# Share sets built from turned members, two stores on another queue, two context tiles earlier, and 16 unread matmuls in front of an inversion

**Profiler page.** The page is one execution under the profiler, slowest core; times in us unless marked ns, Lnnn a source line. Parts: engine busy times, 40 slices in busy tenths (PEclk is TensorE's granted clock), DMA queues, the critical chain, the costliest instruction groups (busy, mean ns, idle before and its releaser), DMA issues.

```text
span 645.1 us, 7589 instructions
## 1 busy us (share of the span) xinstructions
PE 491.1 (76%) x1994; PEld 258.3 (40%) x2006; DVE 304.5 (47%) x1518; ACT 245.3 (38%) x458; POOL 247.2 (38%) x231
## 2 busy tenths in 40 slices
PE   3899997668600000655899989999999999999994
PEld 3554335445400000323445444445444445444441
DVE  6888974999998885899864220000000000000000
ACT  3675576554500000284286722223322223322221
POOL 4002903000000000005534265676675677666852
PEclk9899999786655555685899999999999999999998
DMA  8912425960016001373796955877786797778874
GB/s 282 376 39 83 142 58 143 264 169 10 2 23 238 1 1 28 134 301 115 260 256 173 338 132 100 161 135 134 133 156 120 139 162 138 128 139 152 149 115 63
DMA packets 55595, 91.76 MB, mean 142 GB/s; under 512 B 19263, under 2 KB 19263, under 8 KB 55395
## 3 DMA queue, kind: packets, MB, share of 16 engines
q0 software_dynamic: 18560, 45.10, 37.0%
q1 hardware_dynamic: 32000, 36.93, 17.8%
q10 hardware_dynamic: 4995, 9.25, 4.6%
HBM read 50.05 MB, written 41.21 MB: 141 GB/s over the span
## 4 chain that ended last, share of the span: by engine, by line
PE 58%; DVE 31%; issue 3%; ACT 3%; DMA 3%; POOL 0%; SPq 0%; ACTq 0%; DVEq 0%
PE psum L1676 39%; PE psum L1449 8%; DVE met L873 5%; PE psum L1661 5%; DVE waves L796 4%; DVE tokens L876 3%; DVE tokens L811 2%; PE psum L1425 2%; DVE shf L787 2%; DVE tokens L938 2%; DVE tokens L799 2%; PE psum L1603 1%; DVE tokens L790 1%; DVE stage L724 1%; DVE waves L786 1%
## 5 line engine op out<-in xcount | busy, mean ns | idle before, releaser
L1676 PE MATMUL psum<-big,tokens 128*128 x624 | 283.2, 597 | 0.0
L1676 PEld LDWEIGHTS psum<-big,tokens 128*128 128x128 f32 x624 | 113.6, 192 | 114.0 <-issue 114.0
L631 POOL DMA_INDIRECT tokens<-x_rows,gather_ids x78 | 84.3, 1080 | 44.4 <-issue 17.1
L644 POOL DMA_INDIRECT out_dram<-work,add_ids x40 | 63.4, 1586 | 54.3 <-DMA out_dram<-work,add_ids 19.2
L644 POOL DMA_INDIRECT out_dram<-prow,add_ids x38 | 63.0, 1658 | 45.6 <-DMA out_dram<-work,add_ids 14.9
L651 POOL DMA_DIRECT2D out_dram<-tokens x4 | 3.4, 858 | 168.8 <-DVE tokens L938 168.8
L1369 ACT ACTIVATE work<-psum,tile_shares 128x512 f32<-128x512 f32 x40 | 27.4, 686 | 106.5 <-PE psum L1676 95.5
L1369 ACT ACTIVATE prow<-psum,tile_shares 128x512 f32<-128x512 f32 x38 | 26.0, 685 | 92.1 <-PE psum L1676 92.1
L1449 PE MATMUL psum<-big,aT 128*80 128x512 f32 (+1 forms) x128 | 60.3, 601 | 0.0
L1335 ACT ACTIVATE stage<-tokens,nm 128x512 f32<-128x512 f32 x32 | 21.5, 710 | 95.1 <-DVE tokens L938 95.1
L1661 PEld LDWEIGHTS psum<-ident,tokens 128*128 128x128 f32 x312 | 39.2, 143 | 45.0 <-issue 40.7
(11 more groups left out here) (321 smaller groups left out, 625.3 us busy)
## 6 DMA issues: line engine op xcount, KB each, us to landing
tokens<-in_x_dram SPq DMA_DIRECT2D x16, 1024.0 KB, 11.6
stage<-in_L_ffn_expert_w_dram ACTq DMA_DIRECT2D x8, 1024.0 KB, 7.5
x_rows<-stage SPq DMA_DIRECT2D x32, 256.0 KB, 2.5
out_dram<-tokens POOLq DMA_DIRECT2D x4, 1024.0 KB, 5.2
out_dram<-tokens SPq DMA_DIRECT2D x4, 1024.0 KB, 9.4
tokens<-dist_rows SPq DMA_DIRECT2D x52, 64.0 KB, 3.0
dist_rows<-work SPq DMA_DIRECT2D x16, 160.0 KB, 2.0
dist_rows<-prow SPq DMA_DIRECT2D x5, 256.0 KB, 11.0
```

Source lines behind the costliest of these rows:

```text
L631: pool.indirect_dma_start(out=xin[:, n % UX, :], out_offset=None, in_=x2_d[b][:, :], in_offset=bass.IndirectOffsetOnAxis(ap=gids[:, b, j:j ...
L644: pool.indirect_dma_start(out=out_d.rearrange("b t c -> (b t) c"), in_=yout(n), in_offset=None, out_offset=bass.IndirectOffsetOnAxis(ap=ai ...
L1676: ins = nc.tensor.matmul(psum[:, UP + n % UP, :], xinT[:, n % UX, c, :], expT[:, bass.ds(own, 1), c, :].rearrange("p o d -> p (o d)"), sta ...
```

**Timings so far.**

- runs: 646.87, 648.34, 648.29 us, median 648.29 us
- the profiled execution: 646.84 us, its span 645.1 us
- PE (TensorE) busy: 491.1 us, 76% of the span
- DVE (VectorE) busy: 304.5 us, 47%
- ACT (ScalarE) busy: 245.3 us, 38%
- POOL (GpSimd) busy: 247.2 us, 38%
- chain that ended last: PE 58%, DVE 31%, issue 3%, ACT 3%, DMA 3%
- PE line 1676 (`expert`): 624 matmuls, 283.2 us

**Computes.**

```python
def _align_one(small, large):
    R = _dtw_cost(_pairwise_euclidean(small, large))
    i_idx, j_idx, valid = _backtrack(R, T_small, T_large)
    contrib = small[i_idx] * valid[:, None]
    return zeros((T_large, d)).at[j_idx].add(contrib)

def _L0_ffn_ref(x, gate_w, expert_w):
    logits = xf @ gate_w.T
    w, sel = top_k(logits, 2)
    w = softmax(w, axis=1)
    w_full = zeros((n, 8)).at[arange(n)[:, None], sel].add(w)
    expert_out = einsum('nc,edc->ned', xf, expert_w)
    return einsum('ne,ned->nd', w_full, expert_out)

x = x + tanh(g_xattn[0]) * vmap(_align_one)(ctx_1024, _layernorm(x))
x = x + tanh(g_ffn[0]) * _L0_ffn_ref(_layernorm(x), gate_w, expert_w)
```

**Patch.**

1. `members_turned` (ScalarE) copies a batch's 0/1 member set into a second layout, slots outermost (`members_by_slot`); `lay_shares` then makes three products of 1248 elements, one for each piece, instead of one of 3744 elements that read the members with a stride.
2. The stores of token groups 2 and 3 move from the GpSimd queue to SyncE's, which issues them once the second gather has landed.
3. Context tiles 16 and 17 and the second half of batch 1's gate products go ahead of the first `turn`; `count(1)` goes behind expert tile 1.
4. On VectorE `ids(0)` and `scales(0)` go between the two halves of `cells(1, 0)`, and `shares_by_tile(0)` into `choose(1)`.
5. The `squares` of batch 1 are dealt out differently over the expert tiles.
6. 16 matmuls of 128x512 into PSUM bank 6, which nothing reads, stand in front of `invert(0)`.

```diff
+        def members_by_slot(b):
+            at = 24 if b == 0 else 8
+            rows = x[:, at:at + 8, :].rearrange("p t c -> p (t c)").bitcast(BF16)
+            return rows[:, SETS * JT * KT:(SETS + 1) * JT * KT].rearrange("p (i j) -> p i j", j=JT)
...
-        SQUARED = [[], [], [16, 17], [18, 19], [20, 21], [22, 23], [24, 25], [26, 27, 28], [29, 30, 31]]
+        SQUARED = [[], [], [16, 17], [18, 19], [20, 21, 22], [23, 24, 25], [26, 27], [28, 29, 30], [31]]
...
-        ALIGNED = [[16, 17], [18, 19], [20, 21, 22], [23, 24, 25], [26, 27, 28], [29, 30, 31]]
+        ALIGNED = [[], [18, 19], [20, 21, 22], [23, 24, 25], [26, 27, 28], [29, 30, 31]]
...
             for t in range(TB):
                 x2_out(t)
+            sp.wait_ge(s_xi[1], 16)
+            for g in (2, 3):
+                sp.dma_start(out_v[g], x[:, GT * g:GT * g + GT, :]).then_inc(s_out[g], 16)
             sp.wait_ge(s_invs, 1)
...
             for n in range(UX):
                 gather(n)
-            tokens_out(2)
-            tokens_out(3)
...
-            def cells(b, half):
+            def cells(b, half, between=lambda: None):
...
+                between()
                 for k, rows in enumerate((pmain, prest)):
...
-            def choose(b):
+            def choose(b, between=lambda: None):
...
+                        between()
                     else:
                         mark.then_inc(s_hot, 1)
...
-                member = sets[:, SETS - 1, 0:1, 0:1].rearrange("p j i -> p (j i)")
-                v.tensor_tensor(by_slot(sets), spread(member, [[1, KT], [0, PARTS], [KT, JT]]),
-                                spread(pieces[:, 0, 0:1], [[1, KT], [KT, PARTS], [0, JT]]),
-                                ALU.mult).then_inc(s_shareh, 1)
+                v.wait_ge(s_mem, b + 1)
+                for m in range(PARTS):
+                    ins = v.tensor_tensor(by_slot(sets)[:, :, m, :], members_by_slot(b),
+                                          spread(pieces[:, m, 0:1], [[1, KT], [0, JT]]), ALU.mult)
+                ins.then_inc(s_shareh, 1)
...
-            cells(1, 0)
-            ids(0)
-            scales(0)
+            cells(1, 0, lambda: (ids(0), scales(0)))
             cells(1, 1)
             lay_shares(0)
-            choose(1)
+            choose(1, lambda: shares_by_tile(0))
             for t in (16, 17):
                 add_context(t)
-            shares_by_tile(0)
             place_choices(1)
...
+            def members_turned(b):
+                act.wait_ge(s_oneh, b + 1)
+                nc.scalar.copy(members_by_slot(b), sets_of(b)[:, SETS - 1, :, :].rearrange("p j i -> p i j")).then_inc(s_mem, 1)
...
             root(0)
+            members_turned(0)
             shares(0)
...
                 copy_out(n)
+                if n == 5:
+                    members_turned(1)
...
                     rank(0)
+            for _ in range(16):
+                nc.tensor.matmul(psum[:, 6, :], onesq[:, :], pmain[:, 0, 0:GW], start=True, stop=True)
             invert(0)
...
             pe.wait_ge(s_x1, TB)
+            align(16)
+            align(17)
+            for t in range(TB + TB // 2, NT):
+                gated(t)
             turn(0)
...
                 expert(n, own)
                 if n == 0:
-                    for t in range(TB + TB // 2, NT):
-                        gated(t)
+                    invert_shares(0)
+                if n == 1:
+                    count(1)
                 if n == 5:
                     invert(1)
                 if n < len(ALIGNED):
                     for t in ALIGNED[n]:
                         align(t)
-                if n == 0:
-                    invert_shares(0)
-                    count(1)
```

More of the change, by code:

```diff
@@ L369, in flamingo_block @@
         s_shareh = sem("shares_laid")
+        s_mem = sem("members_turned")
         s_invs = sem("shares_inverted")
```

**Predicted.** The prediction took TensorE's stream of expert tiles to set the end after 295 us; terms of 2.0, 1.5, about 1, 1.7 and 3.07 us made 9.3 us together, giving 639.3 us, range 636.0 to 643.5 us.

**Outcome.** New time over old: 0.9887, so faster.

The changed kernel took 639.77 us, the median of four runs (638.7 to 643.31), against 647.75 us before: a ratio of 0.9887, with a 95% interval of 0.9845 to 0.993. The profiled execution took 640.57 us, its span 638.8 us, so the two traces differ by 6.3 us where the medians differ by 8.0 us.

A forecast was written before the change was run, and what follows sets the result against it.

The forecast's parts named there:

- From 380 us on TensorE is busy throughout, so what its stream gains before reaches the end one for one: TensorE's expert-tile stream sets the end after 295 us; time gained before 380 us was to shorten the kernel equally.
- 2.0 us of gates and context tiles go into an idle stretch in front of the first tile: Between expert 0's end and the share inversion: gates and context tiles 16 and 17 move before the first turn, 2.0 us.
- TensorE loses time to batch 0's share product: Between 300 and 378 us TensorE was said to lose time first to batch 0's share sets, then batch 1's.
- 2.5 us of waiting around the choices go: Before expert 1: the 1.5 us wait for batch 1's choices goes, plus about 1 us of gap after the count.
- 1.7 us by the clock in expert 1: Expert 1's eight matmuls drop from 5.29 us to the next tile's 3.60 us, if the clock no longer falls: 1.7 us.
- The 3.07 us wait for batch 1's product goes, by the shorter product and an earlier root, with ScalarE's squares dealt out in another way: On TensorE, the 3.07 us wait for batch 1's share product disappears, through the shorter product and the earlier root.
- Three products would take 2.4 us, 4 us if the broadcast operand runs slower: VectorE's 6.54 us share product becomes three of 1248 elements: 2.4 us from 0.81 us each, or 4 us.
- The 16 matmuls might keep the clock up for expert 0, counted as nothing: Unread matmuls during TensorE's wait for the pads: up to 0.9 us more at expert 0, left out of the sum.
- Slower if the stores hold back the first gathers: Two stores delay each of four gathers by 3 us: 12 us lost against 9 gained, about 651 us; slower: 0.05.
- the sum of 9.3 us: Total gain forecast on TensorE's stream from the gates and context tiles, choices, expert 1's clock and batch 1's product wait.

**Why the prediction was right.**

The forecast was 639.3 us, and 639.77 us was measured. The main cause is that TensorE's stream of expert tiles loses less time in two places. At its start, gates and context tiles fill an idle stretch, and the stream no longer stands still for batch 1's choices (1.47 us before); later it no longer waits for batch 1's share product (3.07 us before). Two parts of the change do this between them, TensorE's new list and the shorter share product. Putting back both gave 646.97 us, beside 647.99 us for the kernel before in the same runs; the old list alone gave 642.83 us, the old product alone 642.57 us. So by the medians each is worth some 3 us while the other stays, and together 7 of the 8 us. The other parts of the change together leave a ratio of 0.9974 (0.9953 to 0.9994). The intervals show that either part gains without the other (0.9886 to 0.9938 for the new list with the old product, 0.9897 to 0.9946 for the reverse) and that both together gain more than the rest of the change; that each adds to the other rests on medians and traces, as the changed kernel's own interval, 0.9845 to 0.993, overlaps those two.

The steps of the forecast, by the profile:

- *From 380 us on TensorE is busy throughout, so what its stream gains before reaches the end one for one.* It does: expert 11 starts 6.16 us earlier (371.44 for 377.60 us), and the span is 6.3 us shorter.
- *2.0 us of gates and context tiles go into an idle stretch in front of the first tile.* The first inversion of shares starts at 308.12 instead of 310.05 us, 1.93 us earlier. But the sum came about in another way: the stretch was not quite long enough, expert 0 starts 1.14 us later, and its matmuls are 0.93 us faster, 3.60 for 4.53 us.
- *TensorE loses time to batch 0's share product.* Not by a wait of its own: in the kernel before, the product ended at 308.03 us and the inversion started at 310.05 us with no idle time before it. VectorE's choices came behind the product, at 308.51 us. Only with the new list and the old product did TensorE wait for it, 0.80 us.
- *2.5 us of waiting around the choices go.* From the start of that inversion to the start of expert 1 the kernel before took 5.47 us, the changed one 2.47 us: 3.0 us, of which some 0.4 us is the count itself, now behind expert 1. The reason given was half wrong. The choices were to start 3 us sooner; they started 1.4 us sooner (VectorE's first reduction at 307.10 instead of 308.51 us), and TensorE counts them at 314.02 us, not before the old 313.68 us. It is the count's place behind expert 1 that lets TensorE work through that time: with the old list it stood 2.10 us idle in front of the count. The earlier start took both parts: with the old list the reduction waited 1.48 us for the gate products behind expert 0 and began at 309.61 us, with the old product it began at 309.79 us.
- *1.7 us by the clock in expert 1.* Its matmuls took 3.60 instead of 5.29 us; the granted clock was 0.72 over 315 to 321 us before, and 1.00 over 310 to 315 us in the changed kernel. With both parts undone they took 4.85 us, with either one undone 3.60 us, so neither part alone accounts for this term.
- *The 3.07 us wait for batch 1's product goes, by the shorter product and an earlier root, with ScalarE's squares dealt out in another way.* It is gone. The shorter product does it: 0.52 us of wait were left with the old list and the new product, 2.67 us with the old list, the old product and the new deal of the squares. That deal alone was thus not enough.
- *Three products would take 2.4 us, 4 us if the broadcast operand runs slower.* They took 4.20 us, 1.46 us each; 2.4 us was mis-sized. It cost nothing, as neither inversion waits for them. In the row it was taken from, both operands step from one element to the next. By the Trainium skill, "VectorE: DVE Perf Modes", section "What auto-detection actually checks", two results a cycle need every tensor to be 16-bit with a step of one; the share is one element read 39 times. The trace agrees: 1.46 us here, 0.81 us for 1248 elements with a step of one.
- *The 16 matmuls might keep the clock up for expert 0, counted as nothing.* Rightly so. Expert 0 took 3.69 us without them. It took 5.64 us with them and the old list: over 295 to 305 us the granted clock then was 0.50, the lower level of 1.2 GHz, and 0.66 in the changed kernel. There the gates and context tiles keep TensorE busy from 298.8 us, and the clock rises before expert 0 begins (0.50 over 295 to 300 us, 0.81 over 300 to 305 us).
- *Slower if the stores hold back the first gathers.* They did not: with the stores back on GpSimd's queue the kernel took 640.57 us, not to be told from the changed kernel by the scatter.

Two costs were left out of the sum of 9.3 us, and they are why the profiled pair differs by 6.3 us only. TensorE, ahead by 6.42 us at expert 2, ran up against VectorE: it waited 0.92 us to write context tile 20, whose bank VectorE frees only after it has placed batch 1's choices, and 1.1 us of the lead went. And the wait for batch 1's first gathered tile grew from 1.45 to 2.26 us. That gather took some 7.8 us in both kernels, beside 4 MB of output stores in both; the wait grew because it went out only 4.59 us earlier while TensorE came 5.33 us earlier. After it the clock was lower (0.77 over 364 to 370 us, 1.00 in the kernel before), and expert 10 took 4.80 instead of 3.60 us. Together these are 3.1 us. With batch 1's output stores held back until gather 13 had landed, that wait was gone and expert 10 took 3.60 us, but the time was 639.23 us, not clearly better.

That the forecast came within 0.5 us is in part luck. The sum is 3.0 us too large for the profiled pair; taken from the median of 648.29 us it gives 639.0 us, and nothing in the forecast accounts for the 0.3 us on top; and the four runs of the changed kernel lie between 638.7 and 643.31 us.

That gather wait also goes with the scatter. In the profiled executions of the changed kernel, of the one with the old product and of the one with the stores back on GpSimd's queue, it was 2.26 to 3.83 us long and expert 10 took 4.80 to 5.30 us; without the 16 matmuls it was 1.72 us, expert 10 took 3.60 us, and that execution, 638.08 us, was the fastest of these four. That the wait makes the scatter was not tested.

**What to carry to other kernels.**

In a stream that bounds the end, look at the engine's own list first: work of the next phase that stands behind a wait can fill an idle stretch in front of it, and a step whose input comes late belongs behind a tile that is ready. Shorten the producer as well; by the medians neither alone reached the gain of both here. Then follow the lead tile by tile to the end, since each microsecond won at the start meets the next limit, here a PSUM bank that VectorE had not yet emptied, and a gather beside the output stores.

**What the runs showed of the hardware.**

Beside a share product, GpSimd's gather waited for one VectorE instruction and not for the run of them. The first row is the gather of tile 4 in the changed kernel with the old share product put back, the second the product that ran beside it (POOL and DVE timelines):

```profile
304.39 6.27 POOL L640 DMA_INDIRECT tokens<-x_rows,gather_ids  x1 [2.20 <-PE psum L1673]
...
303.35 6.52 DVE L1079 TENSOR_TENSOR tokens<-tokens,ar 128x3744 bf16<-128x3744 bf16 x1
```

The same in the changed kernel: the POOL timeline, and the view of the product's line (min/median/max ns of one).

```profile
303.60 1.67 POOL L640 DMA_INDIRECT tokens<-x_rows,gather_ids  x1 [1.78 <-PE psum L1677]
```

```profile
L1080 DVE TENSOR_TENSOR tokens<-tokens,ar x6: 1451/1457/1459, 303.0 to 364.7; 128x1248 bf16<-128x1248 bf16 x6
```

The long product ends at 309.87 us, the gather 0.79 us later. In the kernel before, a gather beside the long product took 7.06 us and ended 0.78 us after it. The first of the three short ones ends at 302.99 + 1.46 = 304.45 us, the gather 0.82 us later, while the second still runs. So cutting one VectorE instruction into three let GpSimd in after the first. By the Trainium skill, "SBUF — State Buffer", section "SBUF: two separate sides", a VectorE instruction with two inputs in SBUF can hold the port pair that it shares with GpSimd for its whole length, against a GpSimd operation that reads SBUF; these ends agree with it. No run shows that it moved the time.

A strided read of bf16 cost about the same on both engines here: the old product took 6.54 us for 3744 elements, 1.75 ns each, and ScalarE's turning copy 2.31 us for 1248, 1.85 ns each, against 0.88 ns in a ScalarE copy of 4096 elements (3.59 us) that reads each element 32 times over and writes without a stride. ScalarE paid that where it was not waited for: VectorE's products have no idle time before them.
